# Attention features in two passes of TensorE, with the attention stage in a new order on four engines

**Profiler page.** The page is one execution under the profiler, slowest core; times in us unless marked ns, Lnnn a source line. Parts: engine busy times, 40 slices in busy tenths (PEclk is TensorE's granted clock), DMA queues, the critical chain, the costliest instruction groups (busy, mean ns, idle before and its releaser), DMA issues.

```text
span 1530.9 us, 26384 instructions
## 1 busy us (share of the span) xinstructions
PE 1394.9 (91%) x8396; PEld 1227.4 (80%) x8460; DVE 747.2 (49%) x1464; ACT 488.6 (32%) x813; POOL 426.8 (28%) x426
## 2 busy tenths in 40 slices
PE   5787887899999999999999999998999589999996
PEld 2465676799999999999999899997888468777785
DVE  7855334335354454544454544536444534444641
ACT  7411332221033333423242423332122213444531
POOL 7431423344330101010110101005323333434332
PEclk9999999999999999999999999999999689999998
DMA  4100111255410000000000000003244456666852
GB/s 158 47 28 35 60 41 56 73 169 157 118 42 15 27 14 27 14 27 14 14 27 14 27 14 14 0 6 107 68 151 161 152 174 203 203 203 200 266 158 55
DMA packets 58101, 127.79 MB, mean 83 GB/s; under 512 B 7626, under 2 KB 28826, under 8 KB 58048
## 3 DMA queue, kind: packets, MB, share of 16 engines
q1 hardware_dynamic: 48016, 96.79, 18.5%
q0 software_dynamic: 10032, 30.30, 8.2%
HBM read 91.46 MB, written 37.43 MB: 84 GB/s over the span
## 4 chain that ended last, share of the span: by engine, by line
PE 74%; DVE 8%; DMA 6%; issue 6%; ACT 3%; DVEq 1%; SPq 1%; POOL 1%; POOLq 0%; ACTq 0%
PE PB L1608 7%; PE PB L1610 7%; PE PB L1609 7%; PE PB L1644 5%; PE PB L1667 5%; PE PB L1511 4%; PE PB L1797 4%; PE PB L1798 3%; PE PB L1800 3%; DMA ebb<-expert_b 3%; PE PB L1592 2%; PE PB L1593 2%; PE PB L1594 2%; PE PB L1552 2%; PE PB L1553 2%
## 5 line engine op out<-in xcount | busy, mean ns | idle before, releaser
L1608 PE MATMUL PB<-xh,hw 128*128 128x416 f32 (+1 forms) x576 | 204.8, 356 | 0.0
L1610 PE MATMUL PB<-xh,hw 128*128 128x416 f32 (+1 forms) x576 | 203.0, 353 | 0.0
L1609 PE MATMUL PB<-xl,hw 128*128 128x416 f32 (+1 forms) x576 | 202.8, 352 | 0.0
L1797 PE MATMUL PB<-mwh,mth 128*128 128x512 f32 x368 | 148.2, 403 | 4.9 <-DVE mwl L1467 4.3
L709 POOL CAST hw<-hraw 128x1024 fp32r<-128x1024 f32 x24 | 25.4, 1060 | 454.7 <-PE PB L1610 450.6
L1511 PE MATMUL PB<-ohs,ohd 128*128 x471 | 105.8, 346 | 49.3 <-DVE ohs L1149 33.0
L1798 PE MATMUL PB<-mwl,mth 128*128 128x512 f32 x368 | 143.7, 391 | 0.0
L1511 PEld LDWEIGHTS PB<-ohs,ohd 128*128 x534 | 51.6, 97 | 102.3 <-issue 85.1
L1147 DVE TENSOR_SCALAR ohd<-iota,dc 128x128 f16 x178 | 59.3, 333 | 114.0 <-PE PB L1511 98.7
L1800 PE MATMUL PB<-mwh,mtl 128*128 128x512 f32 x368 | 113.7, 390 | 0.0
L1608 PEld LDWEIGHTS PB<-xh,hw 128*128 128x128 f32 x576 | 108.6, 189 | 1.4 <-ACT qf L977 0.3
(11 more groups left out here) (276 smaller groups left out, 3085.5 us busy)
## 6 DMA issues: line engine op xcount, KB each, us to landing
mraw<-expert_w SPq DMA_DIRECT2D x64, 512.0 KB, 9.0
count_rests<-ATf POOLq DMA_DIRECT2D x9, 640.0 KB, 3.3
xrow<-x SPq DMA_DIRECT2D x40, 128.0 KB, 2.9
y_scratch<-xrow SPq DMA_DIRECT2D x40, 128.0 KB, 2.0
yrow<-y_scratch SPq DMA_DIRECT2D x20, 256.0 KB, 3.0
x2n_half<-xhat SPq DMA_DIRECT2D x20, 256.0 KB, 2.3
out<-x SPq DMA_DIRECT2D x9, 512.0 KB
ATf<-wg SPq DMA_DIRECT2D x32, 128.0 KB, 2.2
```

The costliest lines, as they stand in the source:

```text
L1608: mm(bank(i, n), hw[:, wi, 0, k, :], xh[:, k, c0:c0 + n], start=(k == 0), stop=False)
L1609: mm(bank(i, n), hw[:, wi, 0, k, :], xl[:, k, c0:c0 + n], start=False, stop=False)
L1610: ins = mm(bank(i, n), hw[:, wi, 1, k, :], xh[:, k, c0:c0 + n], start=False, stop=(k == KT - 1))
L1797: mm(y[c], mth[:, k, :], mwh[par][:, k, c * CW:(c + 1) * CW], start=(k == 0), stop=False)
```

**Timings so far.**

| what | value |
|---|---|
| time, median of 3 runs | 1536.93 us (1535.33 to 1537.56) |
| profiled execution, its own time | 1532.44 us |
| its span | 1530.9 us |
| TensorE busy (matmuls), share of the span | 1394.9 us, 91% |
| VectorE busy | 747.2 us, 49% |
| ScalarE busy | 488.6 us, 32% |
| GpSimd busy | 426.8 us, 28% |
| from 600 to 680 us, one pair: TensorE, VectorE, ScalarE, GpSimd busy | 78.08, 39.17, 27.54, 10.27 us |
| granted clock of TensorE, 600 to 680 us | 1.00 |

**Task.**

```python
def _apply_kernel(x, orf):
    m, d_k = orf.shape
    proj = jnp.einsum('bhld,md->bhlm', x, orf) / d_k ** 0.25
    norm = jnp.sum(x * x, axis=-1, keepdims=True) / (2.0 * math.sqrt(d_k))
    return (jnp.exp(proj - norm) + EPS) / math.sqrt(m)
...
q = split(x @ Wq.T + bq)
k = split(x @ Wk.T + bk)
v = split(x @ Wv.T + bv)
q_phi = _apply_kernel(q, orf)
k_phi = _apply_kernel(k, orf)
kv = jnp.einsum('bhlm,bhld->bhmd', k_phi, v)
ksum = jnp.sum(k_phi, axis=2)
num = jnp.einsum('bhlm,bhmd->bhld', q_phi, kv)
den = jnp.einsum('bhlm,bhm->bhl', q_phi, ksum)
out = num / den[..., None]
```

**Change tried.** The feature product becomes two passes. `tk` stays (high rows over low rows) and meets `orfh`, whose two halves are the same. The second pass meets a new tile `nk`, half of which holds the high part of the projection again, and the other half the squares, with `orfn`, half of which is the low part of `orf` and the other half -1. To fit in 64 rows, the squares of 64 values are first added in two halves to 32 rows, then split into 32 high rows and 32 rests. For each third ScalarE now makes one bias, two high copies and four squares of 32 rows (before: one bias, one square of 128 rows, two high copies); VectorE makes two copies to `nk`, two lows, one addition of squares, two copies of their high part and two rests (before: two copies, two lows, two rests). The waits of the buffers are counted anew.

TensorE's order in a pair is new as well: the key projection of the next pair is put between and around the query features of this one, and the key features between the value and query projections; the first key feature and two thirds of the value projection of a pair are made at the end of the pair before. ScalarE and VectorE follow that order. GpSimd waits for three points in the pair before it splits a weight. The diff, cut:

```diff
+KEYS_OVER = (-4, -2, 0, 7, 9, 10)
+TURNED = (-3, -2, -2, -1, 0)
+VALUE_TILES = ((0, 3), (3, 3), (6, 2), (8, 2))
+KEYS_NEED = (1, 2, 2, 3, 3)
...
-START = 1
+START = 5
...
-            g.memset(negr[:, :].bitcast(F32), -1.0).then_inc(a_cst, 1)
+            g.memset(orfn[:, :, :].bitcast(F32), -1.0).then_inc(a_cst, 1)
...
-            g.tensor_tensor(orfl[:, :], qf[:, 0:M], orfh[:, :].bitcast(F32), ALU.subtract).then_inc(a_cst, 1)
+            pool.wait_ge(a_cst, 8)
+            g.tensor_tensor(orfn[0:64, 0], qf[0:64, 0:M], orfh[0:64, :].bitcast(F32), ALU.subtract).then_inc(a_cst, 1)
+            g.tensor_tensor(orfn[64:128, 1], qf[64:128, 0:M], orfh[64:128, :].bitcast(F32), ALU.subtract).then_inc(a_cst, 1)
...
             with pool.Fori(0, KT - 1) as j:
-                for i in range(3):
-                    split_head(j + 1, i)
+                pool.wait_ge(kph_ready, 10 * j + 1)
+                split_head(j + 1, 0)
+                pool.wait_ge(aux_done, START + 12 * j + 4)
+                split_head(j + 1, 1)
+                pool.wait_ge(qph_ready, 12 * j + 4)
+                split_head(j + 1, 2)
...
-                act.wait_ge(s_done, START + 6 * j + i)
                 apart(act)
                 a.activation(qf[:, 0:n], bank(i % 3, n), ACT.Identity,
                              bias=biasT[:, wi, ds(j, 1)]).then_inc(qf_ready, 1)
                 act.wait_ge(qf_ready, 3 + 6 * j + i + 1)
-                a.activation(sqf[:, 0:n], qf[:, 0:n], ACT.Square, scale=SQ_SCALE).then_inc(sq_ready, 1)
-                act.wait_ge(sq_ready, START + 6 * j + i + 1)
-
-                act.wait_ge(phi_done, START + 22 * j + (10 if i >= 3 else 0))
-                a.activation(sk[0:64, 0, c0:c0 + n], sqf[0:64, 0:n], ACT.Copy)
-                a.activation(sk[64:128, 1, c0:c0 + n], sqf[64:128, 0:n], ACT.Copy).then_inc(s_hi, 1)
+                act.wait_ge(phi_done, START + 22 * j + KEYS_OVER[i])
+                a.activation(tk[0:64, 0, c0:c0 + n], qf[0:64, 0:n], ACT.Copy)
+                a.activation(tk[64:128, 1, c0:c0 + n], qf[64:128, 0:n], ACT.Copy).then_inc(t_hi, 1)
+                one, two = squares[i % 2]
+
+                act.wait_ge(s_done, START + 6 * j + i)
+                a.activation(one[64:96, 0:n], qf[0:32, 0:n], ACT.Square, scale=SQ_SCALE)
+                a.activation(two[64:96, 0:n], qf[32:64, 0:n], ACT.Square, scale=SQ_SCALE)
+                a.activation(one[0:32, 0:n], qf[64:96, 0:n], ACT.Square, scale=SQ_SCALE)
+                a.activation(two[0:32, 0:n], qf[96:128, 0:n], ACT.Square, scale=SQ_SCALE).then_inc(sq_ready, 1)
...
+            def begin_pair(j):
+
+                values(j, 0)
+                key_exp(j, 0, 0)
+                values(j, 1)
+                key_exp(j, 0, 1)
+                values(j, 2)
+                for i in range(2, TT // 2):
+                    key_exp(j, 0, i)
+                for i in range(4):
+                    key_exp(j, 1, i)
+                project(j, 3, 2)
+                key_exp(j, 1, 4)
+                project(j, 4, 2)
+                project(j, 5, 2)
+                for i in range(6):
+                    query_exp(j, 0, i)
                 if not last:
+                    project(j + 1, 0, 0)
+                for i in range(6):
+                    query_exp(j, 1, i)
+                if not last:
+                    project(j + 1, 1, 0)
+                    project(j + 1, 2, 0)
+                    begin_pair(j + 1)
...
+            def stack_lows(j, i):
                 c0, n = THIRDS[i % 3]
                 dve.wait_ge(qf_ready, 3 + 6 * j + i + 1)
-                dve.wait_ge(phi_done, START + 22 * j + (10 if i >= 3 else 0))
-                v.tensor_copy(tk[0:64, 0, c0:c0 + n], qf[0:64, 0:n])
-                v.tensor_copy(tk[64:128, 1, c0:c0 + n], qf[64:128, 0:n]).then_inc(t_hi, 1)
+                dve.wait_ge(phi_done, START + 22 * j + KEYS_OVER[i])
+                v.tensor_copy(nk[0:64, 0, c0:c0 + n], qf[0:64, 0:n])
+                v.tensor_copy(nk[64:128, 1, c0:c0 + n], qf[64:128, 0:n])
                 dve.wait_ge(t_hi, 6 * j + i + 1)
                 v.tensor_tensor(tk[64:128, 0, c0:c0 + n], qf[0:64, 0:n], tk[0:64, 0, c0:c0 + n].bitcast(F32), ALU.subtract)
                 v.tensor_tensor(tk[0:64, 1, c0:c0 + n], qf[64:128, 0:n], tk[64:128, 1, c0:c0 + n].bitcast(F32),
                                 ALU.subtract).then_inc(t_done, 1)
-                dve.wait_ge(s_hi, 6 * j + i + 1)
-                v.tensor_tensor(sk[64:128, 0, c0:c0 + n], sqf[0:64, 0:n], sk[0:64, 0, c0:c0 + n].bitcast(F32), ALU.subtract)
-                v.tensor_tensor(sk[0:64, 1, c0:c0 + n], sqf[64:128, 0:n], sk[64:128, 1, c0:c0 + n].bitcast(F32),
+            def stack_squares(j, i):
+                c0, n = THIRDS[i % 3]
+                one, two = squares[i % 2]
+                dve.wait_ge(sq_ready, START + 6 * j + i + 1)
+                v.tensor_tensor(one[0:96, 0:n], one[0:96, 0:n], two[0:96, 0:n], ALU.add).then_inc(s_hi, 1)
+                dve.wait_ge(s_hi, 2 * (6 * j + i) + 1)
+                v.tensor_copy(nk[64:96, 0, c0:c0 + n], one[64:96, 0:n])
+                v.tensor_copy(nk[0:32, 1, c0:c0 + n], one[0:32, 0:n]).then_inc(s_hi, 1)
+            def stack_rests(j, i):
+                c0, n = THIRDS[i % 3]
+                one, two = squares[i % 2]
+                dve.wait_ge(s_hi, 2 * (6 * j + i) + 2)
+                v.tensor_tensor(nk[96:128, 0, c0:c0 + n], one[64:96, 0:n], nk[64:96, 0, c0:c0 + n].bitcast(F32), ALU.subtract)
+                v.tensor_tensor(nk[32:64, 1, c0:c0 + n], one[0:32, 0:n], nk[0:32, 1, c0:c0 + n].bitcast(F32),
                                 ALU.subtract).then_inc(s_done, 1)
+            def stack(j, i):
+                stack_lows(j, i)
+                stack_squares(j, i)
+                stack_rests(j, i)
...
+                for i in range(1, 4):
+                    key_eps(j, 0, i)
+                    if i >= 2:
+                        keep_values(i - 2)
+                key_eps(j, 0, 4)
+                for i in range(2, 4):
+                    keep_values(i)
+                keep_products(0)
+                for i in range(4):
+                    key_eps(j, 1, i)
+                stack(j, 3)
+                key_eps(j, 1, 4)
+                stack(j, 4)
+                stack(j, 5)
+                keep_products(1)
+                for i in range(6):
+                    query_eps(j, 0, i)
+                keep_outputs(0, 0)
                 if not last:
+                    stack_lows(j + 1, 0)
+                keep_outputs(0, 1)
+                for i in range(2):
+                    query_eps(j, 1, i)
+                if not last:
+                    stack_squares(j + 1, 0)
+                query_eps(j, 1, 2)
+                if not last:
+                    stack_rests(j + 1, 0)
+                for i in range(3, 6):
+                    query_eps(j, 1, i)
+                if not last:
+                    stack_lows(j + 1, 1)
+                keep_outputs(1, 0)
+                if not last:
+                    stack_squares(j + 1, 1)
+                    stack_rests(j + 1, 1)
+                keep_outputs(1, 1)
+                if not last:
+                    stack_lows(j + 1, 2)
+                keep_turned(0)
+                keep_turned(1)
+                if not last:
+                    stack_squares(j + 1, 2)
+                    stack_rests(j + 1, 2)
+                    key_eps(j + 1, 0, 0)
+                keep_turned(2)
+                keep_turned(3)
...
+            def project_third(j, wi, i, between=None):
+                c0, n = THIRDS[i]
                 pe.wait_ge(a_w, START + 3 * j + wi + 1)
...
                     for k in range(KT):
...
+                    if between and k < KT - 1:
+                        between(k)
+                ins.then_inc(proj_done, 1)
+            def key_features(j, h, i):
+                f = 5 * h + i
+                pe.wait_ge(exp_done, 22 * j + f + 1)
+                pe.wait_ge(t_done, START + 6 * j + KEYS_NEED[i])
+                pe.wait_ge(s_done, START + 1 + 6 * j + KEYS_NEED[i])
+                for q in range(2):
+                    at = slice((2 * i + q) * P, (2 * i + q + 1) * P)
+                    o = bank(3 + f % 2)[:, q * M:(q + 1) * M]
+                    mm(o, tk[:, h, at], orfh[:, :], start=True, stop=False)
+                    ins = mm(o, nk[:, h, at], orfn[:, h], start=False, stop=True)
+                ins.then_inc(phi_done, 1)
...
+                    pe.wait_ge(s_done, START + 1 + 6 * j + 4 + (i // 2 if h == 0 else 2))
                     mm(bank(3 + f % 2, n), orfh[:, m], tk[:, h, c0:c0 + n], start=True, stop=False)
-                    mm(bank(3 + f % 2, n), orfl[:, m], tk[:, h, c0:c0 + n], start=False, stop=False)
-                    mm(bank(3 + f % 2, n), negr[:, m], sk[:, h, c0:c0 + n], start=False, stop=True).then_inc(phi_done, 1)
```

(164 more changed lines are left out.)

104 lines of the change are left out of this document (25 added, 79 removed).

**Predicted.** TensorE was taken to bound the attention, busy 78.08 of 80 us. From 1537 us, 37 for removed matmuls and 8 for the order were subtracted and 2 for the last pair added: 1494 us, range 1481 to 1507.

**Outcome.** Faster: a run takes 2.4% less time than it did.

The kernel takes 1499.62 us (median of 4 runs, 1497.00 to 1502.32) against 1537.24 us before; the ratio is 0.9756, with a 95% interval of 0.9734 to 0.9778. It is faster by 37.6 us. The profiled execution took 1501.28 us.

The account below looks back on a forecast made before the run.

Parts of the forecast that it names:

- The removed pass: TensorE in each pair: 12 query and 20 key matmuls fewer save 4.7 us, all on the path, 37 us over eight pairs.
- The order: TensorE in each pair: projections between features remove waits, some new ones come; 1 us net a pair, 8 us in all.
- the two terms: Attention's eight pairs: 37 us from fewer matmuls and 8 us from the new order, both subtracted from 1537 us.
- The work beside the path: ScalarE gets 10 us and VectorE 11 us more a pair, beside the path; both keep room.
- The last pair: End of the attention: less to put between, so it may give back some 2 us.
- The first pair: Start of the attention: counted like all eight pairs, 4.7 us from fewer matmuls and 1 us from the order.
- The named way to a slower end: ScalarE and VectorE's longer chain stands open once a pair, 7 us against 4.7 saved: 1555 us; chance of slower 0.05.

**Why the prediction was right, and where its steps were wrong.**

The forecast was 1494 us with a range of 1481 to 1507, and 1499.6 was measured, against 1537.2 before. The range held, and that the number came so near was in part luck. For the six pairs in the middle the forecast meant 34.2 us (5.7 each) and the profiles show 44.1; the first pair gained 2.7 us less than forecast and the last one 15.9 us less, so that the errors nearly cancel.

**The main cause.** Two passes instead of three in a new order shorten each pair of heads of the loop from 80.00 to 72.64 us. With a third pass put back in the new order a pair took 76.82 us and the kernel 1525.4 us: the pass is worth 4.2 us a pair, the order 3.2. The first pair and the last one fall short of it: 34.95 us are gained by the end of the attention, where eight pairs at 7.36 us would be 58.9.

**The removed pass** was put at 4.7 us a pair, by the distance of matmul starts. It measured 4.2: right in mechanism, 0.5 us too large. The difference stands at the key features: with a pass less, the distances from their starts to the next ones fell by 1.9 us a pair, where 20 matmuls at 0.12 us had been counted as 2.4.

**The order** was put at 1 us net a pair, on the ground that TensorE was idle for only 1.9 us a pair. With three passes in either order it measured 3.2. Recorded idle time was too small a measure: it fell by only 0.8 us a pair (1.9 to 1.1), while the distances from a feature's matmul to the next start, summed over a pair, fell from 17.5 to 14.8 us. Matmuls overlap in the records, so a late start can count as busy time (a feature's two starts are 0.30 us apart behind a wait and 0.20 without).

**That the two terms can be added** was taken for granted. It was not tried as such, but one run speaks against it: with the query features made in a row and the next pair's key projection behind them, two passes and all, the kernel took 1532.4 us, within 0.4% of the time before. TensorE then waited 1.00 and 1.68 us in a pair, and its clock was 0.50 for some 7 us. A pair took 78.5 us, 5.9 more than in the new order, which is more than the pass is worth. With three passes the whole new order is worth 3.2 us a pair, so the two seem to depend on each other. The old order as it was, with two passes, was not run, so the size of that dependence stays open.

**The work beside the path** was said to fit, ScalarE and VectorE having room. ScalarE got 9 us a pair more, as forecast (10); VectorE got 5 and not 11. It had been priced at 0.62 us for each added step, and two of the three added in each third are copies of 0.37 us, which makes 8 of the 11; the rest was not traced. In the loop the fit holds, but only by the place of GpSimd's splits, which the forecast left out of its sum. With its three waits removed, so that a split starts as soon as its room is free, the kernel took 1545.9 us, slower than before the change: in the pair looked at, one VectorE step of 0.43 us took 2.12 and TensorE waited 1.5 us for what came behind it; in every pair of the loop TensorE's clock was then 0.50 for 10 to 14 us.

**The last pair** was expected to give back 2 us of its gain. It became 12.2 us longer than before, where the forecast had it gain 3.7: this step, 15.9 us off, failed most. It has no next pair's projections to put between, so the last query third, its chain of nine VectorE steps, is waited for. GpSimd's split of the output weights fell on that chain and made it 10.1 us instead of 4.6: TensorE stood for 6.5 us. Then the clock was 0.50 for some 40 us, and 80 output matmuls that take 9 us took 17.5. With the split held back the wait was 1.1 us, which shows that GpSimd made it, but the clock fell too. With matmuls that nobody reads in the wait, and VectorE as late as ever, the clock stayed at 1.00 through the wait and fell for some 10 us behind it. From the outputs of the seventh pair to the end of the attention, 90.0 us in the profile of after, it took 84.7 us in the first case and 84.0 in the second. But the same last pair, unchanged, took 85.4 us in a profile of the kernel with the query features in a row, where the clock was 0.50 for 20 us. So how the loss is shared between the wait and the clock is not settled, and that the clock could be kept up through the whole pair was not shown.

**The first pair** gained 3.0 us instead of 5.7 (4.7 and 1). In the profile ScalarE starts 4.4 us later than before (428.28 instead of 423.90), behind GpSimd's memsets and the split of `orf`; 1.9 us of that GpSimd was late already. This was read from the traces and not tried. Three other profiles, of kernels with the same code up to there, put the end of this stretch from 2 us earlier to 6 us later; in the two late ones the clock was 0.50 for some 14 us in it.

**The named way to a slower end**, the chain standing open in every pair, is what the kernel with features in a row shows, though with 1.0 us and not 7, and it costs more by the clock (3.4 us a pair) than by the added waiting (2.4). In the kernel after the chain stands open once, in the last pair, for 6.5 us.

**What to carry to other kernels.**

Shortening the bounding engine's work pays only as far as the order keeps it fed: check the last turn of a loop, which has nothing to put between, by itself. Price a wait on TensorE with the half clock that may follow it, here matmul time doubled over 7 to 41 us, not by its own length. Place the work of an engine beside which VectorE's steps stretch, as GpSimd's subtractions did here, where VectorE idles; here its place in the loop was worth 46 us, more than the whole change. And take a second profile of the same code before putting a few us down to an edit.

**What the runs showed of the hardware.**

- In the loop of two kernels TensorE's waits of 1.0 and 1.7 us (query features in a row) or of 1.5 and 0.6 us (GpSimd's splits early) went with a granted clock of 0.50 for some 7 us, or for 10 to 14 us, in every pair.
- Shorter waits did so once in a while: in the profile with the last pair's waits filled a single loop pair took 75.79 us instead of 72.6 (its clock was 0.74 from 890 to 900 us), behind waits of 0.26 and 0.56 us that the other pairs had too, at 1.00. Two executions can differ by 3 us through one such pair.
- How long it lasts differs as well: behind a wait of 6.5 us, in the same code of the last pair, the clock was 0.50 for some 41 us in one profile and for some 20 in another.
- In the first pair of the kernel after, TensorE waited 1.86 and 0.56 us and stayed at 1.00; with the last split held back, the same waits and the same code up to there, it went to 0.50:

```profile
450.00:455.00 5.00, 4.12 (x35) 3.89 (x35) 1.99 (x6) 0.00 (x0) 1.82 (x2) 1.00 0.35 105
```

```profile
451.55 8.80 PE L1750 MATMUL PB<-vt,kphi 128*128 128x65 f32 x40 [0.56 <-DVE vt L1324]
```

  The first row is the window of the kernel after, the second the key products of the other, at twice their length.
- Beside GpSimd's subtraction of 128 x 1024 values a VectorE step of 0.4 us took 2.1; beside the splits of 128 x 512 nine steps took 10.1 us together instead of 4.6, single ones 1.5 to 3.6 times their length.
